# Two attention layers and a routed feed-forward on one core: values and turned probabilities in fp32, q halves placed by transfers, last stage spread over engines

## The chip, the cores and the metric

One core of a Trainium2 chip (trn2) runs the whole program in one launch. The metric is the device time in microseconds; the figure for a kernel is the median of its runs. Engines: TensorE (PE, with PEld for its weight loads), VectorE (DVE), ScalarE (ACT), GpSimd (POOL) and SyncE (SP), which issues most transfers. Line numbers, as L477, are those of the kernel before.

## The reference, cut to what matters

```
x, ctx: 64 sequences x 64 tokens x 128;  16 heads of 8 dimensions
x1 = x + cross_attention(norm(x), ctx)       # HID = 64 per head, causal, key mask, fp32
f  = self_attention_with_rope(norm(x1))      # h = layernorm(norm(x1) + f Wo + bo) * g1 + be1
p  = softmax(h Wg + bg); top 2 of 8 experts, renormalised
y  = sum over the two: p_e * (gelu(h W1_e + b1_e) W2_e + b2_e)
out = x1 + (layernorm(h + y) * g2 + be2)
```

All of it is fp32. In both attentions a head's output is softmax(scores) times the values of its 8 dimensions.

## The kernel before, in words

The 64 sequences are cut into 8 groups of 8 (GROUPS, NB), that is 512 tokens or 4 tiles of 128 a group. The program has four parts: the cross attention (phase x), the self attention (phase f), gate and table of the experts, and the experts with the last stage. x and f share one body each per engine (`pe_phase`, `act_phase`, `dve_phase`), looped over groups by `loop_groups`; a step b of a body is one sequence n with all 16 heads.

**One step.** TensorE writes the scores of sequence n+1 into one of two banks (L331, eight products of a stationary 128x128 q and 64 moving columns; in x a mask product L327 comes first). DVE takes the row maximum (L463) and subtracts it (L469, "shift"). ScalarE takes the exponential (L424). TensorE turns the probabilities (L342, four transposes), ScalarE copies them as fp16 (`act_pt_hi`, L429), DVE makes the fp16 rest (`dve_pt_lo`, L477), and TensorE multiplies with the values three steps late (`pe_values`, L357 to L359): for each of four pairs of heads hi x hi, hi x lo and lo x hi, 34 moving columns each. The output has both parities of heads in all rows, so only half of it is wanted. Every second step DVE takes the reciprocal of the sums (L484) and multiplies four quarters (L492) into heads by token.

**Order.** Each engine runs its own fixed program: TensorE in step b the products of values n-3, the scores n+1, the transposes n-1; ScalarE exp n, copy n-1; DVE maximum n, pt_lo n-2, shift n, heads. `prepare_ahead` adds one piece of the next group's work to each step: piece (b+3) mod 8, so pieces 0 to 2 run in steps 5 to 7 two groups ahead, and pieces 3 to 7 in steps 0 to 4 one group ahead. In x, k_lo (L1033) is in piece 1, the q product (L929) in piece 2, q_lo (L1036) in piece 3. In f the k products (L711, L712) are in piece 2, turned_k on DVE and the q products in piece 3, turned_q in piece 4, the value products (L718) and v_hi (L755) in piece 5, v_lo (L788) in piece 6, q_lo (L796) in piece 7.

**q through DRAM.** A score product takes two heads at once: q in `q_stack` has 4 strips of rows per part (hi, lo, hi), a half u of each strip for heads of one pair, and a zero where the other parity j stands. `by_parity` (L522) multiplies q_hi on ScalarE and q_lo on DVE with a column of zeros and ones for each j; in x ScalarE does the same with the constants (L1013). `sp_stacks` (L589) then writes q to DRAM (two writes of 256 KB) and reads it back in six transfers of 16 rows and 128 KB each (L618), in x also four of 2 rows (L623). It waits for the writes before the reads (L614), and TensorE waits for the reads before a group's first scores (L321). All of it is on the SP queue, behind the k writes and reads and, in x, the loads of ctx.

**Values.** In x GpSimd copies ctx to v_hi and subtracts to v_lo (L1062, L1064); in f ScalarE and DVE do (L755, L788).

**Last stage** (after the experts). SP loads the two expert rows of a group's tokens (L1418). DVE adds them and z (L1722, L1724), takes statistics; GpSimd adds the shift to the residual (L1818, skip) and then runs four small operations one behind the other (`pool_scales`, L537: variance plus eps, power, negative, centre); ScalarE normalises (L1459), DVE scales and adds (L1738, L1743), ScalarE issues the store (L1466). One group per parity buffer is in the pipeline.

The few lines that a sentence can't say:

```
ahead, parity = (g + 1, 1 - par) if b + EARLY < NB else (g + 2, par)        # L188
sp.wait_ge(p.kq_wr, 16 * p.writes * (g + 1))                                # L614
pe.wait_ge(p.kq_rd[par], of_parity(g, par, 16 * p.reads))                   # L321
```

## Time and profile before

| | |
|---|---|
| median of 3 runs | 878.99 us (877.31 to 881.84) |
| the profiled execution, its own time | 878.59 us |
| its span, first to last instruction | 876.6 us |
| mean granted clock of TensorE | 0.752 |
| busy: PE, DVE, ACT, POOL | 569.7, 599.1, 380.7, 331.8 us (65, 68, 43, 38%) |
| phase x, phase f | about 49 to 289 us, 289 to 552 us |
| gate and table, experts, last stage | 568 to 629, 629 to 824, 824 to 876 us |

The page gives busy time by engine, by slice of the span and by group of instructions. A clock of 1.00 is 2.4 GHz and 0.50 is 1.2 GHz; a value between is the mean over a stretch. A timeline row is a start in us, a duration in us, the engine and the line, and in square brackets the idle time of the engine before it with what ended it. In a row that merges several instructions (x8) the duration is from the first start to the last end. Instructions of DVE overlap their neighbours by some 0.08 us, so from start to start is less than a duration. A windows row gives the window, then for each engine busy us and the number of instructions.

### The profile page before, as it was taken

The page shows a single profiled execution, that of the slowest core. Times are in us where ns is not written, and L with a number is a line of the kernel's source. Part 1 is how long each engine was busy: PE and PEld are TensorE (multiplying, and loading weights), DVE is VectorE, ACT ScalarE, POOL GpSimd, SP SyncE. Part 2 cuts the span into 40 slices and gives each one's busy share as a digit, 9 for nine tenths or more (in the row PEclk, how much of TensorE's full clock was granted, in tenths as well). Part 3 has the DMA queues.
Part 4 walks back from the last instruction along what each step waited for, and adds up shares of the span by engine and source line. Part 5 has one row for each costly group of instructions (what it writes and reads, how often), then busy time and mean ns, then how long its engine had stood idle before and what let it go on. Part 6 is the DMA issues. An engine that isn't in the chain of part 4 may idle for free. (4 is left out here: it accounts for less than half of the span.)

```text
span 876.6 us, 19265 instructions
## 1 busy us (share of the span) xinstructions
PE 569.7 (65%) x5302; PEld 430.1 (49%) x5303; DVE 599.1 (68%) x1767; ACT 380.7 (43%) x868; POOL 331.8 (38%) x372
## 2 busy tenths in 40 slices
PE   2665777777876757667666757380288888899400
PEld 0633554555554535445445445280167677777300
DVE  6267988999888679888789788329534444344375
ACT  3044465554644424445355354221145555556233
POOL 7260222112220211333233311402877777734375
PEclk9976777877796857867767757555589999899855
DMA  6666554463403033132131240060222222212242
GB/s 132 122 158 119 116 120 96 96 104 78 86 14 78 31 60 88 36 61 76 27 78 62 28 98 1 7 219 19 59 74 78 78 70 79 75 52 53 74 136 84
DMA packets 67500, 68.33 MB, mean 78 GB/s; under 512 B 11784, under 2 KB 50253, under 8 KB 67431
## 3 DMA queue, kind: packets, MB, share of 16 engines
q1 hardware_dynamic: 58568, 56.35, 28.9%
q0 software_dynamic: 4640, 9.07, 2.9%
q10 hardware_dynamic: 4224, 2.10, 0.8%
q8 instruction: 32, 0.52, 0.3%
q14 instruction: 36, 0.29, 0.1%
HBM read 43.22 MB, written 24.78 MB: 78 GB/s over the span
## 5 line engine op out<-in xcount | busy, mean ns | idle before, releaser
L424 ACT ACTIVATE probs<-shifted 128x512 f32<-128x512 f32 x128 | 80.3, 628 | 183.1 <-DVE shifted L469 183.0
L342 PE MATMUL bank<-ident,probs 128*128 128x128 f32 x512 | 111.3, 356 | 10.6 <-ACT probs L424 9.3
L477 DVE TENSOR_TENSOR pt_lo<-bank,pt_hi 128x512 f16<-128x512 f32 x128 | 87.7, 685 | 28.7 <-ACT pt_hi L429 27.8
L463 DVE TENSOR_REDUCE row_max<-bank 128x8 f32<-128x512 f32 x128 | 87.0, 680 | 10.5 <-PE bank L331 9.1
L357 PE MATMUL bank<-v_hi,pt_hi 128*128 128x34 f16 x512 | 56.0, 187 | 55.3 <-DVE pt_lo L477 54.1
L1787 POOL DMA_INDIRECT y_rows<-y_out,dest x72 | 71.6, 994 | 50.6 <-DVE y_out L1707 36.7
L429 ACT ACTIVATE pt_hi<-bank 128x512 f16<-128x512 f32 x128 | 74.5, 582 | 33.0 <-PE bank L342 32.8
L1537 PE MATMUL bank<-w,hidden 128*128 x576 | 88.1, 300 | 0.8 <-DVE y_biased L1565 0.8
L357 PEld LDWEIGHTS bank<-v_hi,pt_hi 128*128 128x128 f16 x512 | 45.2, 102 | 88.2 <-DVE pt_lo L477 75.6
L1766 POOL DMA_INDIRECT sent_rows<-rows_out,slots_out x64 | 67.1, 1049 | 55.3 <-DVE slots_out L1625 36.1
L469 DVE TENSOR_TENSOR shifted<-bank,row_max 128x512 f32<-128x512 f32 x128 | 87.0, 679 | 0.1
L1527 PE MATMUL bank<-xe_hi,w_hi 128*128 128x128 f16 x288 | 67.5, 236 | 27.3 <-DVE xe_lo L1565 18.8
L1450 ACT ACTIVATE hidden<-bank,b 128x128 f32<-128x128 f32 x288 | 82.3, 368 | 2.5 <-PE bank L1527 0.8
L342 PEld LDWEIGHTS bank<-ident,probs 128*128 128x128 f32 x512 | 73.4, 180 | 17.1 <-ACT probs L424 16.8
L1537 PEld LDWEIGHTS bank<-w,hidden 128*128 128x128 f32 x576 | 75.8, 205 | 5.8 <-issue 1.3
L1441 ACT ACTIVATE xe_hi<-bank 128x128 f16<-128x128 f32 x72 | 20.0, 277 | 118.3 <-PE bank L1519 118.3
L1527 PE MATMUL bank<-xe_lo,w_hi 128*128 128x128 f16 x288 | 65.6, 230 | 0.0
L1527 PE MATMUL bank<-xe_hi,w_lo 128*128 128x128 f16 x288 | 65.4, 229 | 0.0
L492 DVE TENSOR_TENSOR heads_out<-bank,row_inv 64x64 f32<-64x64 f32 x256 | 56.9, 222 | 4.8
L358 PE MATMUL bank<-v_lo,pt_hi 128*128 128x34 f16 x512 | 54.1, 183 | 0.0
L359 PE MATMUL bank<-v_hi,pt_lo 128*128 128x34 f16 x512 | 54.0, 183 | 0.0
L1527 PEld LDWEIGHTS bank<-xe_hi,w_hi 128*128 x288 | 28.8, 100 | 47.8 <-issue 33.1
(230 smaller groups left out, 1308.8 us busy)
## 6 DMA issues: line engine op xcount, KB each, us to landing
q_stack<-dq SPq DMA_DIRECT2D x96, 128.0 KB, 4.5
xr<-sent_rows SPq DMA_DIRECT2D x72, 65.0 KB
ctx_dup<-in_ctx SPq DMA_DIRECT2D x16, 256.0 KB, 5.5
dq<-qj_hi SPq DMA_DIRECT2D x16, 256.0 KB, 2.0
dq<-qj_lo SPq DMA_DIRECT2D x16, 256.0 KB, 2.3
y_in<-y_rows SPq DMA_DIRECT2D x8, 512.0 KB, 3.3
k_stack_x<-dk SPq DMA_DIRECT2D x24, 128.0 KB
k_stack_f<-dk SPq DMA_DIRECT2D x24, 128.0 KB, 2.5
```

The costliest lines, as they stand in the source:

```text
L342: ins = nc.tensor.transpose(pt_bank[b % 2][:, T * P:(T + 1) * P], probs[b % 2][:, 2 * T:2 * T + 2, :], ident[:, :])
L357: nc.tensor.matmul(o, hi, vh, start=True, stop=False)
L424: nc.scalar.activation(probs[b % 2][:, :, :], shifted[b % 2][:, :, :], ACT.Exp).then_inc(p.exp, 1)
L429: nc.scalar.activation(pt_hi[b % 2][:, :], pt_bank[b % 2][:, :], ACT.Copy).then_inc(p.pt_hi, 1)
L463: nc.vector.tensor_reduce(row_max[:, b % 2, :], score_bank[b % 2][:, :].rearrange("p (k t) -> p k t", t=S), axis=AX.X, op=ALU.max).then_in ...
L469: nc.vector.tensor_tensor(shifted[b % 2][:, :, :], score_bank[b % 2][:, :].rearrange("p (k t) -> p k t", t=S), row_max[:, b % 2, :].unsque ...
L477: nc.vector.tensor_tensor(pt_lo[b % 2][:, :], pt_bank[b % 2][:, :], pt_hi[b % 2][:, :], ALU.subtract).then_inc(p.pt_lo, 1)
L1450: ins = nc.scalar.activation(hidden[q % 2][:, c * P:(c + 1) * P], h_bank[q % 2][:, c * P:(c + 1) * P], ACT.Gelu, bias=b1[:, :].rearrange(" ...
L1527: ins = nc.tensor.matmul(h_bank[q % 2][:, c * P:(c + 1) * P], w[:, :].rearrange("p (e f) -> p e f", e=E)[:, bass.ds(e, 1), c * P:(c + 1) * ...
L1537: ins = nc.tensor.matmul(y_bank[q % 2][:, 0:D], hidden[q % 2][:, c * P:(c + 1) * P], w2[:, :].rearrange("p (e f) -> p e f", e=E)[:, bass.d ...
L1766: pool.indirect_dma_start(sent_rows, bass.IndirectOffsetOnAxis(ap=slots_out[par][:, k:k + 1], axis=0), rows_out[par][:, k // TOP, k % TOP, ...
L1787: pool.indirect_dma_start(y_rows, bass.IndirectOffsetOnAxis(ap=dest[q % XBUF][:, :], axis=0), y_out[q % XBUF][:, :], None, bounds_check=NO ...
```

## The change

Values are kept in one fp32 tile `v`, each head followed by a column of ones, and the turned probabilities in one fp32 tile `pt_sb` that ScalarE copies; pt_lo, v_lo and their steps are gone. A step's product is eight fp32 matmuls, for each head pair and parity one, whose stationary operand has the 64 columns of one parity and whose output goes to the 64 rows of its sequence, so that heads come out by token; DVE multiplies them by the reciprocals in one instruction. `by_parity` and its ScalarE and DVE steps are gone: q_hi and q_lo go to DRAM as they are, and twelve reads of 8 rows place each parity's 64 columns of each sequence into `q_stack`, whose other halves stay zero from the start; the constants take four reads likewise. In the last stage GpSimd adds the two expert rows and takes the power, its other small operations go to DVE, the residual's shift is added by GpSimd during the experts, the pipeline is one group deeper, and the loops are written out.

```diff
-VW = 2 * HD + 1
+VW = HD + 1
...
-v_hi = [sba(f"v_hi{i}", [P, NB, H // 2, VW], F16) for i in range(2)]
-v_lo = [sba(f"v_lo{i}", [P, NB, H // 2, VW], F16) for i in range(2)]
+v = [sba(f"v{i}", [P, NB * STACKS, 2, 2, VW]) for i in range(2)]
...
-dq = [nc.dram_tensor(f"dq{i}", (2, P, 2 * TOK), F16, kind="Internal").ap() for i in range(2)]
+dq = [nc.dram_tensor(f"dq{i}", (2, STRIP, STACKS, TOK), F16, kind="Internal").ap() for i in range(2)]
 dk = [nc.dram_tensor(f"dk{i}", (2, P, TOK), F16, kind="Internal").ap() for i in range(2)]
-dc = [nc.dram_tensor(f"dc{i}", (2, H, 2 * TOK), F16, kind="Internal").ap() for i in range(2)]
+dc = [nc.dram_tensor(f"dc{i}", (4, 2, STACKS, TOK), F16, kind="Internal").ap() for i in range(2)]
...
-    pe.wait_ge(p.pt_lo, n + 1)
+    pe.wait_ge(p.pt_sb, n + 1)
     if b % 2 == 0:
         hold(pe, p.heads, n // 2 - 1 if isinstance(n, int) else g * TILES + (b // 2) - 1)
+    bb = b % 2
+    o = av_bank[(b // 2) % 2][S * bb:S * (bb + 1), 0:H * VW].rearrange("p (t u j w) -> p t j u w", t=STACKS, u=2, j=2)
     for T in range(STACKS):
-        o = av_bank[(b // 2) % 2][:, (b % 2) * 8 * VW + 2 * T * VW:(b % 2) * 8 * VW + 2 * (T + 1) * VW]
-        hi, lo = pt_hi[b % 2][:, T * P:(T + 1) * P], pt_lo[b % 2][:, T * P:(T + 1) * P]
-        vh, vl = v_hi[par][:, b, 2 * T:2 * T + 2, :], v_lo[par][:, b, 2 * T:2 * T + 2, :]
-        nc.tensor.matmul(o, hi, vh, start=True, stop=False)
-        nc.tensor.matmul(o, hi, vl, start=False, stop=False)
-        ins = nc.tensor.matmul(o, lo, vh, start=False, stop=True)
+        for j in range(2):
+            ins = nc.tensor.matmul(o[:, T, j, :, :], pt_sb[b % 2][:, T * P + j * S:T * P + (j + 1) * S],
+                                   v[par][:, b * STACKS + T, j, :, :], start=True, stop=True)
...
-def act_pt_hi(act, p, n, b):
+def act_pt(act, p, n, b):
     act.wait_ge(p.pt, n + 1)
     hold(act, p.av, n - 1)
-    nc.scalar.activation(pt_hi[b % 2][:, :], pt_bank[b % 2][:, :], ACT.Copy).then_inc(p.pt_hi, 1)
+    nc.scalar.activation(pt_sb[b % 2][:, :], pt_bank[b % 2][:, :], ACT.Copy).then_inc(p.pt_sb, 1)
...
-def dve_pt_lo(dve, p, n, b):
-    dve.wait_ge(p.pt_hi, n + 1)
-    hold(dve, p.av, n - 1)
-    nc.vector.tensor_tensor(pt_lo[b % 2][:, :], pt_bank[b % 2][:, :], pt_hi[b % 2][:, :],
-                            ALU.subtract).then_inc(p.pt_lo, 1)
 def dve_heads(dve, p, m, i, g, par):
     dve.wait_ge(p.av, 2 * (m + 1))
-    ps = av_bank[i % 2][:, 0:16 * VW].rearrange("p (q w) -> p q w", w=VW)
-    nc.vector.reciprocal(row_inv[:, i % 2, :], ps[:, :, 2 * HD]).then_inc(p.row_inv, 1)
+    ps = av_bank[i % 2][:, 0:H * VW].rearrange("p (h w) -> p h w", w=VW)
+    nc.vector.reciprocal(row_inv[:, i % 2, :], ps[:, :, HD]).then_inc(p.row_inv, 1)
     dve.wait_ge(p.row_inv, m + 1)
     if i == 0:
         hold(dve, p.outT_ps, g)
-    for bb in range(2):
-        for j in range(2):
-            rows = slice(S * j, S * (j + 1))
-            dst = heads_out[par][S * bb:S * (bb + 1), i, :].rearrange("p (k j d) -> p k j d", j=2, d=HD)[:, :, j, :]
-            ins = nc.vector.tensor_tensor(dst, ps[rows, 8 * bb:8 * bb + 8, HD * j:HD * (j + 1)],
-                                          row_inv[rows, i % 2, 8 * bb:8 * bb + 8].unsqueeze(2).broadcast_to([S, 8, HD]),
-                                          ALU.mult)
-    ins.then_inc(p.heads, 1)
+    nc.vector.tensor_tensor(heads_out[par][:, i, :].rearrange("p (h d) -> p h d", d=HD), ps[:, :, 0:HD],
+                            row_inv[:, i % 2, :].unsqueeze(2).broadcast_to([P, H, HD]), ALU.mult).then_inc(p.heads, 1)
...
-def by_parity(eng, p, g, multiply, dst, part):
-    hold(eng, p.kq_wr, 16 * p.writes * g)
-    for j in range(2):
-        ins = multiply(dst[:, :, j, :], part[:, :].rearrange("p (b s) -> p b s", s=S), parity[:, j:j + 1])
-    ins.then_inc(p.qj, 1)
...
-    sp.wait_ge(p.qj, 2 * (g + 1))
-    for c, part in enumerate((qj_hi, qj_lo)):
-        write(dq[par][c], part[:, :, :, :].rearrange("p b j s -> p (b j s)"))
+    sp.wait_ge(p.q_lo, g + 1)
+    for c, part in enumerate((q_hi, q_lo)):
+        write(dq[par][c].rearrange("q t n -> t q n"), part[:, :])
     if p.name == "x":
-        sp.wait_ge(const_j_done, 2 * (g + 1))
-        for c, part in enumerate((const_j_hi, const_j_lo)):
-            write(dc[par][c], part[:, :, :, :].rearrange("p b j s -> p (b j s)"))
+        sp.wait_ge(const_lo_done, g + 1)
+        for c, part in enumerate((const_hi, const_lo)):
+            write(dc[par][:, c].rearrange("r t n -> t r n"), part[:, :])
     sp.wait_ge(p.kq_wr, 16 * p.writes * (g + 1))
     for u in range(2):
-        half = slice(STRIP // 2 * u, STRIP // 2 * (u + 1))
-        for c, part in enumerate(Q_PARTS):
-            sp.dma_start(q_stack[par][STRIP * c + half.start:STRIP * c + half.stop, u, :, :],
-                         dq[par][part].rearrange("(t q) n -> q t n", t=STACKS)[half]).then_inc(p.kq_rd[par], 16)
-        if p.name == "x":
-            for c in range(2):
-                at = CONST_ROW + 4 * u + 2 * c
-                sp.dma_start(q_stack[par][at:at + 2, u, :, :],
-                             dc[par][c].rearrange("(t r) n -> r t n", t=STACKS)[2 * u:2 * u + 2]).then_inc(p.kq_rd[par], 16)
+        for j in range(2):
+            q_of = q_stack[par][:, u, :, :].rearrange("q t (b j s) -> q (t b) j s", j=2, s=S)[:, :, j, :]
+            rows = slice(HD * (2 * u + j), HD * (2 * u + j + 1))
+            for c, part in enumerate(Q_PARTS):
+                sp.dma_start(q_of[STRIP * c + rows.start:STRIP * c + rows.stop],
+                             dq[par][part][rows].rearrange("q t (b s) -> q (t b) s", s=S)).then_inc(p.kq_rd[par], 16)
+            if p.name == "x":
+                at = CONST_ROW + 4 * u + 2 * j
+                sp.dma_start(q_of[at:at + 2], dc[par][2 * u + j].rearrange("c t (b s) -> c (t b) s", s=S)).then_inc(p.kq_rd[par], 16)
...
+px.reads, px.writes, px.v_steps = 19, 6, 2
+pf.reads, pf.writes, pf.v_steps = 15, 4, 2
...
-    if step == 6:
-        hold(dve, pf.av, NB * (g - 1))
-        for half in range(2):
-            dve.wait_ge(pf.v_hi, 2 * g + half + 1)
-            for u in range(2):
-                ins = nc.vector.tensor_tensor(value_views(v_lo[par], half, u), value_ps(half, u),
-                                              value_views(v_hi[par], half, u), ALU.subtract)
-            ins.then_inc(pf.v, 1)
...
-            hi = v_hi[par][rows, :, :, 0:2 * HD].rearrange("p b (t u) w -> p b t u w", u=2)[:, :, :, u, :]
-            lo = v_lo[par][rows, :, :, 0:2 * HD].rearrange("p b (t u) w -> p b t u w", u=2)[:, :, :, u, :]
-            nc.gpsimd.tensor_copy(hi, src).then_inc(px.v, 1)
-            pool.wait_ge(px.v, px.v_steps * g + 2 * u + 1)
-            nc.gpsimd.tensor_tensor(lo, src, hi, ALU.subtract).then_inc(px.v, 1)
-            pool.wait_ge(px.v, px.v_steps * g + 2 * u + 2)
+            src = ctx_dup[par][rows, :, :].rearrange("p b (t u j w) -> p (b t) u j w", u=2, j=2, w=HD)[:, :, u, :, :]
+            nc.gpsimd.tensor_copy(v[par][rows, :, :, u, 0:HD], src).then_inc(px.v, 1)
+            pool.wait_ge(px.v, px.v_steps * g + u + 1)
...
+            for g in range(GROUPS):
+                hold(sp, pm.moe, g - 1)
...
+            def front(g):
                 dve.wait_ge(pm.moe0, g + 1)
-                add(moe[par][:, :, :], moe[par][:, :, :], group_tiles(zs, g)).then_inc(pm.moe, 1)
+                hold(dve, pm.result, g - 3)
+                add(moe[g % 4][:, :, :], y_in[g % 2][:, 0, :, :], group_tiles(zs, g)).then_inc(pm.moe, 1)
                 dve.wait_ge(pm.moe, g + 1)
                 for i in range(TILES):
-                    ins = nc.vector.bn_stats(stats_m[:, i, :], moe[par][:, i, :])
+                    ins = nc.vector.bn_stats(stats_m[:, i, :], moe[g % 4][:, i, :])
                 ins.then_inc(pm.stats, 1)
                 dve.wait_ge(pm.stats, g + 1)
-                dve.sem_inc(pm.passed, 1)
                 for i in range(TILES):
-                    ins = nc.vector.bn_aggr(mean_var_m[par][:, i, :], stats_m[:, i, :])
+                    ins = nc.vector.bn_aggr(mean_var_m[g % 2][:, i, :], stats_m[:, i, :])
                 ins.then_inc(pm.mean_var, 1)
-            def back(g, par):
+                dve.wait_ge(pm.mean_var, g + 1)
+                hold(dve, pm.rstd, g - 1)
+                nc.vector.tensor_scalar(var_eps_m[g % 2][:, :], mean_var_m[g % 2][:, :, 1], EPS, None, ALU.add).then_inc(pm.var_eps, 1)
+            def recenter(g):
+                dve.wait_ge(pm.rstd, g + 1)
+                hold(dve, pm.normed, g - 1)
+                nc.vector.scalar_tensor_tensor(center_m[g % 2][:, :], mean_var_m[g % 2][:, :, 0], -1.0, rstd_m[g % 2][:, :],
+                                               ALU.mult, ALU.mult).then_inc(pm.center, 1)
+            def back(g):
                 dve.wait_ge(pm.normed, g + 1)
-                add(moe[par][:, :, :], moe[par][:, :, :], gain2[:, :].unsqueeze(1).broadcast_to([P, TILES, D]),
+                add(moe[g % 4][:, :, :], moe[g % 4][:, :, :], gain2[:, :].unsqueeze(1).broadcast_to([P, TILES, D]),
                     ALU.mult).then_inc(pm.scaled, 1)
                 dve.wait_ge(pm.scaled, g + 1)
                 dve.wait_ge(pm.skip, g + 1)
-                hold(dve, pm.out[par], of_parity(g, par, 16) - 16)
-                add(result[par][:, :, :], moe[par][:, :, :], skip[par][:, :, :]).then_inc(pm.result, 1)
-            def add_up(g, par):
-                front(g, par)
-                if not first(g):
-                    back(g - 1, 1 - par)
-            for g in range(3):
-                add_up(g, g % 2)
-            with dve.Fori(0, GROUPS // 2 - 2) as i:
-                add_up(i * 2 + 3, 1)
-                add_up(i * 2 + 4, 0)
-            add_up(GROUPS - 1, 1)
-            back(GROUPS - 1, 1)
+                hold(dve, pm.out[g % 2], 16 * (g // 2))
+                add(result[g % 2][:, :, :], moe[g % 4][:, :, :], group_tiles(xa, g)).then_inc(pm.result, 1)
+            for g in range(GROUPS + 2):
+                if g < GROUPS:
+                    front(g)
+                if 1 <= g <= GROUPS:
+                    recenter(g - 1)
+                if g >= 2:
+                    back(g - 2)
...
+            for j in range((GROUPS - AHEAD + 1) * 8, E_TILES):
+                send_back(j, j % 8)
+                if j % 3 == 2 and g < GROUPS:
+                    nc.gpsimd.tensor_tensor(group_tiles(xa, g), group_tiles(xa, g),
+                                            shift2[:, :].unsqueeze(1).broadcast_to([P, TILES, D]), ALU.add).then_inc(pm.skip, 1)
+                    g += 1
+            assert g == GROUPS
+            def add_ys(g):
+                pool.wait_ge(pm.y_in[g % 2], 16 * (g // 2 + 1))
+                nc.gpsimd.tensor_tensor(y_in[g % 2][:, 0, :, :], y_in[g % 2][:, 0, :, :], y_in[g % 2][:, 1, :, :],
+                                        ALU.add).then_inc(pm.moe0, 1)
+            def scale_of(g):
+                pool.wait_ge(pm.var_eps, g + 1)
+                hold(pool, pm.normed, g - 1)
+                nc.gpsimd.tensor_tensor(rstd_m[g % 2][:, :], var_eps_m[g % 2][:, :], power_row[:, 0:TILES], ALU.pow).then_inc(pm.rstd, 1)
+            add_ys(0)
+            add_ys(1)
+            for g in range(GROUPS):
+                scale_of(g)
+                if g + 2 < GROUPS:
+                    add_ys(g + 2)
```

## Rows read from the trace of the kernel before

**Rows 1.** Windows: span, busy (x) of PE, PEld, DVE, ACT, POOL, clock, DMA share, GB/s.

```profile
107.09:244.47 137.38, 104.27 (x1087) 70.70 (x1084) 123.36 (x311) 75.90 (x134) 30.33 (x35) 0.75 0.47 94
342.34:512.46 170.12, 116.32 (x1161) 85.33 (x1160) 145.94 (x381) 81.03 (x150) 49.10 (x58) 0.72 0.27 59
825.00:876.60 51.60, 0.00 (x0) 0.00 (x0) 32.10 (x96) 13.17 (x32) 30.50 (x40) 0.50 0.39 122
```

**Rows 2.** The timeline of DVE in an x group: start us, us, engine, line, operation, tiles.

```profile
107.09 0.68 DVE L463 TENSOR_REDUCE row_max<-bank 128x8 f32<-128x512 f32 x1
107.69 0.68 DVE L477 TENSOR_TENSOR pt_lo<-bank,pt_hi 128x512 f16<-128x512 f32 x1
...
111.98 0.93 DVE L492 TENSOR_TENSOR heads_out<-bank,row_inv 64x64 f32<-64x64 f32 x4
...
114.27 0.59 DVE L535 TENSOR_SCALAR qj_lo<-q_lo,parity 128x512 f16<-128x512 f16 x2
```

**Rows 3.** The timeline of an f group, its write of q and its neighbour's scores.

```profile
409.85 0.34 SPq L592 DMA_DIRECT2D dq<-qj_hi  x1
...
412.57 2.66 SPq L618 DMA_DIRECT2D q_stack<-dq  x6
...
420.86 0.60 PE L331 MATMUL bank<-k_stack_f,q_stack 128*128 128x64 f16 x8 [2.75 <-DMA q_stack<-dq]
...
438.48 1.74 DVE L788 TENSOR_TENSOR v_lo<-bank,v_hi 64x256 f16<-64x256 f32 x4
...
444.89 0.34 SPq L592 DMA_DIRECT2D dq<-qj_hi  x1
```

**Rows 4.** DVE timeline of a step without pt_lo, and the group y_biased.

```profile
55.41 0.68 DVE L463 TENSOR_REDUCE row_max<-bank 128x8 f32<-128x512 f32 x1
56.12 0.69 DVE L469 TENSOR_TENSOR shifted<-bank,row_max 128x512 f32<-128x512 f32 x1
...
L1565 DVE TENSOR_TENSOR y_biased<-bank,b 128x128 f32<-128x128 f32 x72 | 21.0, 291 | 23.4 <-PE bank L1537 18.3 <-issue 1.1
```

**Rows 5.** TensorE timeline: transposes, products, gate products; window of the gate products.

```profile
190.37 1.09 PE L342 MATMUL bank<-ident,probs 128*128 128x128 f32 x4
...
194.02 0.19 PE L357 MATMUL bank<-v_hi,pt_hi 128*128 128x34 f16 x1
...
194.31 0.18 PE L359 MATMUL bank<-v_hi,pt_lo 128*128 128x34 f16 x1
...
194.78 0.63 PE L342 MATMUL bank<-ident,probs 128*128 128x128 f32 x4
...
201.72 0.21 PE L357 MATMUL bank<-v_hi,pt_hi 128*128 128x34 f16 x1 [0.23 <-DVE pt_lo L477]
...
202.05 0.19 PE L359 MATMUL bank<-v_hi,pt_lo 128*128 128x34 f16 x1
...
575.23 1.71 PE L1497 MATMUL bank<-wg,x1T 128*128 128x8 f32 x8
...
575.23:576.80 1.57, 1.57 (x10) 1.57 (x9) 0.43 (x1) 0.60 (x1) 0.00 (x0) 0.50 1.07 343
```

**Rows 6.** DMA: six q reads (GB/s in 40 slices, queue), three k reads, output queue.

```profile
GB/s 0 0 0 0 61 296 276 174 265 174 112 112 123 92 122 112 133 174 92 143 102 122 133 153 122 112 92 123 112 92 133 82 61 21 0 0 0 0 0 0
...
q1 hardware_dynamic: 480, 0.79, 73.1%
...
GB/s 0 0 0 0 0 0 0 0 0 0 0 0 28 140 168 238 252 281 253 239 225 182 210 281 323 281 253 323 239 210 281 323 239 169 168 42 0 28 14 0
...
q10 hardware_dynamic: 4224, 2.10, 0.8%
```

**Rows 7.** The timeline of POOL in the last stage.

```profile
835.34 1.27 POOL L1818 TENSOR_TENSOR skip<-xa,shift 128x512 f32<-128x512 f32 x1 [0.18 <-POOL center_m L544]
...
840.40 1.26 POOL L1818 TENSOR_TENSOR skip<-xa,shift 128x512 f32<-128x512 f32 x1 [0.52 <-POOL center_m L544]
...
842.52 1.36 POOL L544 TENSOR_TENSOR rstd_m<-var_eps_m,power_row 128x4 f32<-128x4 f32 x1 [0.18 <-POOL var_eps_m L544]
```

More of the change, by code:

```diff
@@ L278, in build @@
         q_lo = sba("q_lo", [P, TOK], F16)
-        qj_hi = sba("qj_hi", [P, NB, 2, S], F16)
-        qj_lo = sba("qj_lo", [P, NB, 2, S], F16)
-        parity = sba("parity", [P, 2])
         k_hi = sba("k_hi", [P, TOK], F16)
@@ L339, in pe_transpose @@
             pe.wait_ge(p.exp, n + 1)
-            hold(pe, p.pt_lo, n - 1)
+            hold(pe, p.pt_sb, n - 1)
             for T in range(STACKS):
@@ L567, in body @@
                     dve_max(dve, p, n, b)
-                    if not (first(g) and b < 2):
-                        dve_pt_lo(dve, p, n - 2, (b - 2) % NB)
                     dve_shift(dve, p, n, b)
@@ L640, in build @@
         pf.pe_prepare_after = pf.act_prepare_after = pf.dve_prepare_after = None
-        pf.reads, pf.writes, pf.v_steps = 9, 4, 2
+        pf.reads, pf.writes, pf.v_steps = 15, 4, 2
         pf.k_ps = sem("f_k_ps")
@@ L1810, in _ @@
                     arrive(GROUPS - 1, 1)
-                    with pool.Fori(0, BLOCKS - 1 - (GROUPS - AHEAD)) as i:
-                        for q in range(8):
-                            send_back((i + GROUPS - AHEAD + 1) * 8 + q, q)
-                    def skips(g, par):
-                        hold(pool, pm.result, g - 1)
-                        hold(pool, pm.rstd, g)
-                        nc.gpsimd.tensor_tensor(skip[par][:, :, :], group_tiles(xa, g),
-                                                shift2[:, :].unsqueeze(1).broadcast_to([P, TILES, D]), ALU.add).then_inc(pm.skip, 1)
-                        pool.wait_ge(pm.skip, g + 1)
-                        pool.wait_ge(pm.mean_var, g + 1)
-                        pass_alone(pool, pm)
-                        pool_scales(pool, pm, g, mean_var_m[par], var_eps_m, neg_rstd_m, rstd_m[par], center_m[par],
-                                    pm.var_eps, pm.rstd)
```

120 lines of the change are left out of this document (33 added, 87 removed).

## The prediction

> **What bounds the kernel now.** I first read the stretches of constant rhythm [rows 1]. Five groups of the first attention (x) take 137.38 us, 27.5 each; VectorE (DVE) is busy for 123.36 of it, TensorE for 104.27 at a mean granted clock of 0.75. Five groups of the second attention (f) take 170.12, 34.0 each; DVE is busy for 145.94, so a second wait hides there. The last stage takes 51.6 us, with neither DVE (32.10) nor GpSimd (POOL, 30.50) full. The two remaining parts, gate with table and experts, keep their program but for eight GpSimd additions; they are taken as equal.
>
> The DVE timeline of an x group [rows 2] shows whom the time goes to: row maximum and pt_lo start 0.60 us apart and the shift as far behind, eight times a group; four times a group the four quarter multiplications of the heads hold 0.93, and once the low half's parity product takes 0.59. In f the timeline of one group and its boundary [rows 3] shows the second wait: the parity products go to DRAM at 409.85, six reads are issued from 412.57, and TensorE starts the next group's scores at 420.86, after idling 2.75 for them. So an f group is a closed chain: from its first scores to the next write of q (420.86 to 444.89, 24.0 us), and from a write to the scores behind it (409.85 to 420.86, 11.0). Both are what the change touches, the first by what DVE and TensorE do in steps 0 to 4, the second by the transfers alone.
>
> **DVE, x.** Removed [rows 2]: eight pt_lo at 0.60 (4.8), qj_lo (0.59, of which 0.07 overlaps what follows), and in four head steps 0.93 becomes one multiplication of 128 elements from PSUM, for which the nearest row is y_biased, 0.29 [rows 4]: 2.6. Without pt_lo the shift waits for the maximum's end; steps that had no pt_lo yet show 0.71 instead of 0.60 [rows 4], so 0.9 comes back. DVE falls from 24.7 to 17.7 a group (4.8 + 0.5 + 2.6 - 0.9 = 7.0).
>
> **TensorE.** The twelve fp16 products of a step start within 0.33 us at the low clock level and 0.29 at the high one [rows 5]. They become eight fp32 products with a stationary operand of 64 columns, 18 columns moving. The nearest row is the gate's fp32 product: 128 columns loaded, 8 moving, eight of them in 1.71 us at a granted clock of 0.50, which is 1.2 GHz, 0.21 each [rows 5]. From above each costs that; from below only its moving columns, 18/128 of a transpose (four in 1.09 at 1.2 GHz, 0.63 at 2.4), some 0.04. I take half the gate's price, as half the columns are loaded: 0.86 a step at the low level and 0.43 at the high one, +0.53 and +0.15. The Trainium skill ("TensorE: Matmul & The Clock Gate", LDWEIGHTS) has load time scale with the stationary columns, not with their depth; no row here loads 64, and by it the sum stands, while at the gate's full price it would be the second rival's. An x group's whole issue time I count in moving columns: one cycle each in 16 bits, two in fp32, as the four transposes show. A step has 512 of the mask, 512 of the scores, 4 x 128 in fp32, and the products; the group adds 2560 in fp32 (transposes, w_score, w_const, projection). That is 20.6 us all at 1.2 GHz and 11.5 all at 2.4, and becomes 24.8 and 12.7: 18.8 at the present mean of 0.75. Two engines at 17.7 and 18.8 that feed each other through two-deep buffers do not reach 18.8; before, DVE's 24.7 gave 27.5, 2.8 more. I take 21.5, that is 6.1 less, in seven groups: **-43**.
>
> **Transfers.** This is the part that speaks against the change. A group's six q reads (16 rows each, pieces of 2 KB) become twelve (8 rows, pieces of 128 bytes): half the bytes, eight times the pieces. In x four reads of constants stay four. SyncE issues six in 2.66 us [rows 3], so twelve take 5.3, sixteen 7; each is one instruction of the SP queue, and nothing else of this group stands behind them there but, in x, the next ctx loads and k writes, due five steps later. The rate goes with the number of destination rows: reads of 16 rows run at about 112 GB/s, the k reads of 32 rows at about 240 [rows 6]. At 56 for 8 rows, 32 KB take 0.58 us and twelve take R = 7.0, as the six did. Pieces of 128 bytes are in no row. From below, R is the issue time, 5.3. From above: the output's 512-byte pieces take 27 ns on an engine (0.8% of sixteen engines' 876.6 us over 4224 packets, [rows 6]); at one row an engine 32 such are 0.86 a read, R = 10.4, and where rows share a path as the 2 KB pieces now do (245 ns each: 73.1% of sixteen engines' 8.03 us over 384), up to three times that, 30. I take 9, near the unshared end, since fewer bytes share the path. The Trainium skill ("DMA: Bandwidth & Descriptors", Why a DMA increments its semaphore by 16) spreads a DMA over the largest number up to 16 that divides both slowest dimensions: 8 engines for these reads, 4 for the q writes whose slow dimension is now 4; nothing shown splits a DMA by engine, and by it the writes would take longer than I put. Without it: writes with their landing take 2.7 now (409.85 to 412.57); they halve in bytes, from below 2.0 (two issues and a landing), and their DRAM side falls apart into pieces of 1 KB, from above as slow again, 5.4. I take 3.4.
>
> **f.** From the write of q to the scores: 3.4 + R + 0.6 = 13.0, against 11.0. From scores to write go the parity product (0.7), five pt_lo (3.0), three head steps (1.9) and v_lo (1.74, [rows 3]), 7.3; TensorE's products give back 1.9 over five steps (between 0.15 and 0.53 each). The two engines alternate there (k products, turned_k, q products, turned_q), so what either loses or gains counts nearly in full. 24.0 - 5.4 = 18.6. A group takes 31.6; the five measured ones mean 34.0, of which this one is the longest, so I take 31.6 against 34.0 and leave the group's excess of 1 us as a reserve for waits that I don't see; eight: **-19**. DVE's own work in that time loses three pt_lo and a good half of a head step, about 2.5 us, while the transfers gain 2: it no longer covers them, and that is what is late next.
>
> **x, the same chain.** q_lo comes in step 0, about 4.5 us after the group's first scores (a maximum and shift, a head step, q_lo), and the next scores are due in step 7. 4.5 + 5 (writes, constants) + R + 1.3 + 0.6 = 20.4: just covered at R = 9, binding above 10.
>
> **Last stage.** GpSimd runs skip (1.27), then four small operations in turn of which the power takes 1.36, and DVE and ScalarE wait for its end: skips start 5.06 us apart [rows 7]. It keeps one addition of 1.27 and the power, 2.6 and two waits; the small ones go to DVE, which is busy 32.10/8 = 4.0 a group [rows 1] and loses one addition of about 0.7 for two tiny ones of about 0.1 each. DVE becomes the bound with 3.5 and some 0.4 of waits, 3.9 a group, 1.2 less in seven, while the pipeline a stage deeper costs little at either end: **-9**. The eight additions moved into the expert stage are put between y_rows sends; 1.26 every third tile lies in POOL's idle time there, and would cost up to 10 us in all if it did not.
>
> **Elsewhere.** SyncE's longer list of reads before the first groups and at the passage from x to f: **+4**. ScalarE loses the parity products and POOL x's v_lo, both beside DVE, and the copy of the turned probabilities stays one copy: nothing, and if DVE no longer covers them they are gone all the same. Sum: -43 - 19 - 9 + 4 = -67 from the profiled execution's 878.6 (0.4 below the median, the same for this purpose), **812 us**. Half a per cent, 4.4 us, is about what can be told from no change.
>
> **Rivals.**
> (1) Small pieces set the rhythm: slower. Per group f gains 11.4 - R and x, once bound, 16.1 - R; with the fixed 5 us gained the change pays until R = 14. At R = 18 (1.5 us a read) f loses 54, x 13: about 940 us. For: pieces far below any in the attention, 8 rows only. Against: small packets are short in the trace where they occur, and the bytes halve. The Trainium skill (same page, Specifications) says that DMA below 512 B does a read-modify-write; no run here shows it, and doubling R to 18 by it is this rival. Chance 0.16, of which 0.03 ends within half a per cent of no change.
> (2) TensorE sets it: 64-column loads cost as much as 128-column ones, or the clock stays low. A step costs +1.38 (low) or +0.57 (high), an x group takes TensorE 16 to 32, mean 24; x gains 22, f 8, the stage 9: 843. Chance 0.17. The gate stage speaks for it: TensorE worked without a gap there, on such small products between transposes, and the window [rows 5] still shows 0.50.
> (3) It goes better: denser work brings the clock to 2.4 GHz and R to 6. x 19.5, f 27.5: about 770. Chance 0.15.
> (4) The parts don't add because another wait appears, such as GpSimd's additions in the expert stage or values(n-3) behind exp on ScalarE: 830 at most 860. Chance 0.07.
> The forecast has 0.45. Range 775 to 860: it takes in (2), (4) and most of (3), and leaves out (1) and the tail of (3), 0.2. Faster 0.82, same 0.03, slower 0.15.
>
> **What would show it.** Right: DVE about 18 us busy in an x group of 20 to 23, q_stack's reads over in 9 to 11 us after issue, f groups of 30 to 33 with TensorE waiting 3 to 5 for q_stack, last stage groups of 3.9. Wrong: DMA share near full between issue and scores with f groups over 34 (1); values' products over 0.2 us apart at 1.2 GHz (2); y_rows sends that wait for POOL's own additions late in the experts (4).

## The result: 0.9% slower

The kernel after the change takes 886.35 us (median of 15 runs) beside 879.73 us before: 1.0088 of the time, 95% interval 1.0068 to 1.0108. Forecast were 812 us, range 775 to 860. The profiled execution takes 889.5 us, its span is 886.6 (before 878.6 and 876.6). Its page, in parts: span, busy time, DMA, and three costly groups. Views and pitches below are of one profiled execution a kernel, which is the longest of its runs for e1 (828.3 us), e3 (901.9) and e7 (860.5), while the medians compared are of all runs.

```profile
span 886.6 us, 19569 instructions
...
PE 609.7 (69%) x5814; PEld 482.5 (54%) x5815; DVE 471.3 (53%) x1391; ACT 346.0 (39%) x804; POOL 310.0 (35%) x338
...
DMA packets 111547, 57.34 MB, mean 65 GB/s; under 512 B 62232, under 2 KB 105053, under 8 KB 111479
...
L351 PE MATMUL bank<-v,pt_sb 128*64 128x18 f32 x2048 | 153.1, 220 | 0.0
...
L325 PE MATMUL bank<-k_stack_f,q_stack 128*128 128x64 f16 x512 | 29.0, 205 | 65.1 <-DMA q_stack<-dq 63.7
...
L321 PE MATMUL bank<-mask_rows,mask_pick 65*128 65x512 bf16 (+1 forms) x64 | 26.6, 416 | 42.7 <-DMA q_stack<-dc 41.8
```

VectorE has lost 128 us of work and the kernel is no shorter: TensorE now waits 63.7 us for the q rows in f and 41.8 for the constants in x. The windows of constant rhythm (three x groups, four f groups, the last stage; columns as in [rows 1]) answer to [rows 1].

```profile
108.80:185.00 76.20, 66.49 (x757) 50.66 (x756) 51.92 (x121) 37.35 (x63) 11.35 (x15) 0.90 0.37 88
385.60:536.50 150.90, 101.53 (x1054) 78.94 (x1054) 78.21 (x189) 58.60 (x111) 38.82 (x45) 0.79 0.25 36
847.00:886.00 39.00, 0.00 (x0) 0.00 (x0) 29.20 (x104) 13.18 (x32) 21.57 (x16) 0.50 0.51 162
```

An x group takes 25.4 us for 27.5 before, with DVE at 17.3; an f group takes 37.7 for 34.0, and DVE is busy for half of it. Cut at the first row maxima of the groups, at the first xe_hi, the last y_rows send and the end, the spans compare so:

```
stretch                                    before   after   change   forecast
start to second x group                      79.3    83.3     +4.0
second to last x group                      168.8   155.8    -13.0
last x group to first f group                41.0    38.2     -2.8    -39 (first three)
first to last f group                       235.0   259.2    +24.2
last f group, gate, table to first xe_hi    101.7   106.7     +5.0    -19 (these two)
experts, to the last y_rows send            197.8   201.5     +3.7      0
last stage                                   53.0    41.9    -11.1     -9
sum                                         876.6   886.6    +10.0    -67
```

Where f's time went, on the queue of SyncE and on TensorE (the timeline of one f group after, beside [rows 3]):

```profile
442.84 0.57 SPq L553 DMA_DIRECT2D dq<-q_hi  x1
443.45 0.53 SPq L553 DMA_DIRECT2D dq<-q_lo  x1
447.64 8.47 SPq L581 DMA_DIRECT2D q_stack<-dq  x12
...
460.83 0.60 PE L325 MATMUL bank<-k_stack_f,q_stack 128*128 128x64 f16 x8 [7.79 <-DMA q_stack<-dq]
```

The writes take 4.8 us to land (2.7 before), the twelve reads are issued in 8.47 us, 0.71 each (six at 0.44 before), and from the first issue to the scores it is 13.2 us (8.3 before). So write to scores is 18.0 us instead of 11.0; over five groups 17.6. In x the same list is longer by four constants' reads and by what SyncE does besides:

```profile
140.46 0.57 SPq L553 DMA_DIRECT2D dq<-q_lo  x1
...
145.02 2.13 SPq L581 DMA_DIRECT2D q_stack<-dq  x3
147.19 0.61 SPq L585 DMA_DIRECT2D q_stack<-dc  x1
...
155.44 0.61 SPq L585 DMA_DIRECT2D q_stack<-dc  x1
156.97 1.46 SPq L1010 DMA_DIRECT2D ctx_dup<-in_ctx  x2
158.63 0.47 SPq L1013 DMA_DIRECT2D ctxT<-in_ctxT  x1
159.31 0.35 SPq L553 DMA_DIRECT2D dk<-k_hi  x1
...
163.49 1.27 SPq L566 DMA_DIRECT2D k_stack_x<-dk  x3
165.94 0.62 SPq L553 DMA_DIRECT2D dq<-q_hi  x1
```

Sixteen reads are issued in 11.0 us; then come ctx, the k writes, their landing, the k reads, and 1.2 us after these the next q write. With the landings that it waits for, this list leaves only some 1 to 2 us of a group free (the group shown takes 26.2 us from write to write, the mean is 25.3).

### The profile page after: what moved, and what is told of

Read it like the earlier page. It is cut to its first block and busy times, and to the rows that moved or that the text cites. A ratio compares the mean times of both kernels' runs of the same rounds, so it can differ in the third digit from the quotient of the medians.

```text
span 886.6 us, 19569 instructions
## 1 busy us (share of the span) xinstructions
PE 609.7 (69%) x5814; PEld 482.5 (54%) x5815; DVE 471.3 (53%) x1391; ACT 346.0 (39%) x804; POOL 310.0 (35%) x338
## 5 line engine op out<-in xcount | busy, mean ns | idle before, releaser
L351 PEld LDWEIGHTS bank<-v,pt_sb 128*64 128x64 f32 x2048 | 140.4, 148 | 43.0 <-issue 40.6
L351 PE MATMUL bank<-v,pt_sb 128*64 128x18 f32 x2048 | 153.1, 220 | 0.0
L422 ACT ACTIVATE pt_sb<-bank 128x512 f32<-128x512 f32 x128 | 75.9, 593 | 181.5 <-PE bank L336 181.5
L336 PE MATMUL bank<-ident,probs 128*128 128x128 f32 x512 | 91.7, 308 | 1.8 <-ACT probs L417 1.8
L1450 PEld LDWEIGHTS bank<-w,hidden 128*128 128x128 f32 x576 | 73.0, 198 | 6.3 <-issue 1.4
L325 PE MATMUL bank<-k_stack_f,q_stack 128*128 128x64 f16 x512 | 29.0, 205 | 65.1 <-DMA q_stack<-dq 63.7
L336 PEld LDWEIGHTS bank<-ident,probs 128*128 128x128 f32 x512 | 61.3, 156 | 2.3 <-ACT probs L417 2.2
L325 PEld LDWEIGHTS bank<-k_stack_f,q_stack 128*128 128x128 f16 x512 | 21.1, 104 | 69.0 <-DMA q_stack<-dq 33.7
L321 PE MATMUL bank<-mask_rows,mask_pick 65*128 65x512 bf16 (+1 forms) x64 | 26.6, 416 | 42.7 <-DMA q_stack<-dc 41.8
L991 POOL COPY v<-ctx_dup 64x512 f32<-64x512 f32 x16 | 10.4, 648 | 115.8 <-PE bank L351 113.6
```

The lines of the kernel that those rows point to most:

```text
L325: ins = nc.tensor.matmul(ps[:, k * S:(k + 1) * S], q_stack[par][:, u, T, 2 * b * S:2 * (b + 1) * S], p.k_stack[par][:, T, b * S:(b + 1) * ...
L336: ins = nc.tensor.transpose(pt_bank[b % 2][:, T * P:(T + 1) * P], probs[b % 2][:, 2 * T:2 * T + 2, :], ident[:, :])
L351: ins = nc.tensor.matmul(o[:, T, j, :, :], pt_sb[b % 2][:, T * P + j * S:T * P + (j + 1) * S], v[par][:, b * STACKS + T, j, :, :], start=T ...
L422: nc.scalar.activation(pt_sb[b % 2][:, :], pt_bank[b % 2][:, :], ACT.Copy).then_inc(p.pt_sb, 1)
L1450: ins = nc.tensor.matmul(y_bank[q % 2][:, 0:D], hidden[q % 2][:, c * P:(c + 1) * P], w2[:, :].rearrange("p (e f) -> p e f", e=E)[:, bass.d ...
```

## Experiments

Each was run beside the kernel before on the same chip; ratios are against it. "x" and "f" are the mean pitch of six groups each. For the third to seventh f group, "w to s" is the mean from a group's q write to its scores, and "A" the mean from the scores of the group before to that write.

```
kernel                              us       ratio (95%)               x     f   w to s   A
before                                                               28.1  34.2   10.8  23.3
after                             886.4   1.0088 (1.0068 to 1.0108)  26.0  37.6   17.6  19.8
e1 old q path                     821.7   0.9344 (0.9302 to 0.9386)  24.6  31.4   11.0  20.7
e2 before + new q path            928.6   1.0591 (1.0556 to 1.0626)  27.5  39.4   16.9  22.5
e3 after, old last stage          898.8   1.0212 (1.0170 to 1.0254)  26.2  36.9
e4 e1, twelve reads               864.6   0.9860 (0.9824 to 0.9897)  26.0  34.1   13.9  20.3
e5 after, six reads (q incomplete) 825.9  one run                    21.6  34.1   13.6  20.8
e6 after, two queues              926.0   1.0547 (1.0503 to 1.0591)  31.0  35.7   16.7  19.8
e7 after, one step earlier        852.5   0.9658 (0.9618 to 0.9698)  26.4  32.0   17.8  14.3
e8 e1, one step earlier           804.1   0.9149 (0.9109 to 0.9188)  21.0  30.1   16.7  14.3
e9 after, x product ahead         891.7   1.0166 (1.0098 to 1.0233)  26.9  37.5
e10 e1, x product ahead           843.0   0.9611 (0.9549 to 0.9672)  27.4  31.7
e11 after, waits filled           872.4   0.9927 (0.9895 to 0.9958)  25.2  36.4   18.8  18.2
e12 e8, rstd ahead                791.2   0.8968 (0.8928 to 0.9008)  21.0  28.0   13.6  14.7
```

**e1, the change without its q path.**

```
- sp.wait_ge(p.q_lo, g + 1); write(dq[par][c].rearrange("q t n -> t q n"), part)   # q_hi, q_lo
- twelve reads of 8 rows, one per (u, j, part)
+ sp.wait_ge(p.qj, 2 * (g + 1)); write(dq[par][c], part)                           # qj_hi, qj_lo
+ six reads of 16 rows, one per (u, part)
```

> The kernel after the change, with the q path of before: halves masked by parity on ScalarE and VectorE, four writes, six q reads of 16 rows. Theory (the longer way of the q rows is what was lost): in the second attention stage write to scores is 11 us again instead of 18.0, the group 31 to 32 us instead of 37.7; in the first one the group is 22 to 23 us instead of 25.3; together 810 to 830 us. Rival (TensorE, with the fp32 products in 64 columns, sets both stages): the groups stay at 37 and 25 us and the time within 1% of the kernel after the change.

As the theory had it: w to s is 11.0 again, f 31.4, x 24.6, 6.6% less than before. The rest of the change is worth 58 us; beside it the q path costs 66 (1.0088 - 0.9344 of 880). The windows of two x groups in a row show what is next:

```profile
98.00:120.00 22.00, 21.00 (x262) 16.66 (x263) 17.82 (x42) 15.83 (x28) 3.80 (x5) 1.00 0.74 138
120.00:149.00 29.00, 28.58 (x255) 23.10 (x253) 18.08 (x42) 16.02 (x28) 3.79 (x5) 0.68 0.63 125
```

TensorE is busy for 95 to 99% of both, and its clock makes the one 22 us and the other 29. So rival (2)'s engine, TensorE, is the bound of x as soon as the transfers are out of the way.

**e2, the q path alone.** The kernel before with the other half of that diff.

> The kernel before, with the new way of the q rows and nothing else of the change. Theory: write to scores in the second attention stage goes from 11 to 18 us and the group from 34.0 to 39 to 41 us, since the masks saved give back about 1 us; in the first one VectorE still needs some 26 us and SyncE 24.3, so 27 to 29 us; in all 915 to 940 us. Rival (the transfers are hidden behind the rest, and the loss came with the products or the last stage): 875 to 890 us.

928.6 us, inside the theory's range: the q path alone costs 50 us, 5.2 of them in each f group.

**e3, the last stage.** All edits of the last stage undone, the eight skip additions on GpSimd with them.

> The kernel after the change with the last stage of before: no additions on GpSimd, skip additions back in the last stage. If the last stage's gain is real and the skip additions between the experts' tiles cost nothing, this is slower than the kernel after by 8 x 1.5 = 12 us (898 us). If those additions delay the experts' stage, part of that comes back there and the difference is under 8 us.

1.0212 for 1.0088, some 11 us: the gain is real. From the last y_rows send to the end it is 52.8 us with the old stage and 41.9 with the new one; a group takes some 5.2 and 3.5 us. The experts take 199.9 us without the moved additions and 201.5 with them, but kernels with the same expert program have 197.6 (e6) to 202.2 (e7): a cost of the additions does not stand out of that spread.

**e4, the number of reads.** In e1, each read of 16 rows is split:

```
+ for j in range(2):
+     rows = slice(half.start + HD * j, half.start + HD * (j + 1))
```

> The kernel of e1 with each of the six q reads split into two of 8 rows, pieces still 2 KB: as many issues per group as in the kernel after. If the number of reads sets their price: issues of 0.7 us each, 8.5 us for twelve, write to scores 16 to 18 us, group near 37 us. If the small pieces do: issues stay near 0.44 us each (5.3 us for twelve), write to scores 13 to 14 us, group 33 to 35 us, time 15 to 25 us above e1.

```profile
430.08 0.33 SPq L571 DMA_DIRECT2D dq<-qj_hi  x1
430.45 0.43 SPq L571 DMA_DIRECT2D dq<-qj_lo  x1
432.78 4.12 SPq L599 DMA_DIRECT2D q_stack<-dq  x12
```

Twelve reads of 8 rows in whole pieces are issued in 4.1 us, 0.34 each, so it is not the count that makes 0.7. The group is in the second branch's range, but the time is 43 us above e1, not 15 to 25: the same bytes in twice the reads also land later (first issue to scores 11.3 us for 8.0 in e1), and x loses too, which I had left out. The DMA view shows the reason: while reads of 8 rows run, 51.4% of sixteen engines are busy (434 to 443 us), while reads of 16 rows run, 99.0% (e1, 406 to 411). So the number of rows in a read counts too, and with pieces of 2 KB it is the engines that set the landing.

**e5, the same small pieces in six reads.**

```
- twelve reads of 8 rows, into the j halves
+ six reads of 16 rows (both j), all into half 0
```

> The kernel after, with each pair of q reads (the rows of both parities) joined into one of 16 rows that lands in the halves of one parity only: as many pieces of 128 bytes as in the kernel after, in six reads instead of twelve. It leaves out the rows of the other parity's halves, so half of the scores' terms, and the experts get other tokens: it is read up to the end of the second attention stage only. If the issues on SyncE's queue set the transfer: 6 x 0.7 = 4.2 us instead of 8.4, write to scores 13 to 14 us instead of 17.6, group 33 to 34 us instead of 37.6. If the small pieces set it: the pieces take their 10 us all the same, write to scores 17 us, group 37 us.

```profile
391.61 0.56 SPq L553 DMA_DIRECT2D dq<-q_hi  x1
392.21 0.56 SPq L553 DMA_DIRECT2D dq<-q_lo  x1
396.42 3.95 SPq L580 DMA_DIRECT2D q_stack<-dq  x6
```

3072 pieces of 128 bytes as in the kernel after, and w to s is 13.6 us for 17.6, 4.0 less, with 4.5 us of issues gone. This kernel leaves out half of the scores' terms, so only x and f are read. From one issue to the next it is 0.66 us for 512 pieces, in the kernel after 0.71 for 256, and 0.65 for the constants' 64. So the issue's price goes neither with the pieces nor with the rows, but with the form: rows that fall apart into small pieces. And x, with its chain and SyncE's list both shorter, runs at 21.6 us.

e5 alone doesn't separate the issues from the width, since its reads also have 16 rows for 8; and from 398 to 404 us it keeps sixteen engines 97.9% busy, so once the issues are halved it is the pieces that set the rest. The x groups separate them: in the kernel after, sixteen engines are 24.8% busy while the sixteen reads run (145 to 158.5 us). In e6 below two queues issue the same reads, 8 rows each, from 193.01 on. The first 9.1 us from the first issue, e6 (193.01 to 202.1) and then the kernel after (145.02 to 154.1):

```profile
DMA packets 3763, 0.60 MB, mean 66 GB/s; under 512 B 3432, under 2 KB 3763, under 8 KB 3763
...
DMA packets 2509, 0.33 MB, mean 36 GB/s; under 512 B 2508, under 2 KB 2508, under 8 KB 2508
```

All 3432 small packets are under way in e6 and 2508 in the kernel after, so in x it is the issues. In f the kernel after has 64.8% (449 to 459 us), so there the pieces may hold a smaller part.

**e6, two queues.** ScalarE issues one half's reads, in step 2 of x and step 6 of f.

> The kernel after, with the reads of one half (six q reads, in the first stage two const reads too) issued by ScalarE once the writes have landed. If the issues set the transfer: 4.2 us of them in each queue, write to scores 13 to 14 us, second stage 33 to 34 us a group; first stage 21 to 23 us (SyncE's list falls from 24.3 to 19 us); time 835 to 850 us. If the small pieces set it: both stages as in the kernel after, 880 to 890 us, or slower, as ScalarE pays 4 us of issues a group.

A miss. In x the queues did work side by side (eight reads each, both from 193.01, in 6.3 us and less), but ScalarE had to wait and issue between two exponentials. The timeline of ScalarE in an x group:

```profile
191.69 0.60 ACT L422 ACTIVATE pt_sb<-bank 128x512 f32<-128x512 f32 x1
193.01 2.07 ACTq L590 DMA_DIRECT2D q_stack<-dq  x3
...
197.99 0.66 ACTq L594 DMA_DIRECT2D q_stack<-dc  x1
198.81 0.63 ACT L417 ACTIVATE probs<-shifted 128x512 f32<-128x512 f32 x1 [6.53 <-issue]
```

The next exponential starts after 6.5 us of idle, and every engine follows: x takes 31 us. In f w to s falls by 0.9 only: ScalarE's six reads start at 450.86, 3.4 us behind SyncE's at 447.48, as its program has normedT ahead of them, which waits for TensorE until 450.77. So f was no test of two queues side by side. The Trainium skill ("DMA: Bandwidth & Descriptors", Issuing engines are not separate DMA queues) has a second issuing engine save issue time alone; it did save it here, and on an engine within the softmax the price was higher.

**e7, one step earlier.**

```
- EARLY = 3
+ EARLY = 4
```

and the old group's transposes, projection and residual a step earlier with it.

> The kernel after, with the preparation of the next group (and the old group's last projection) one step earlier in every engine's program; transfers as they are. Theory (a closed chain from the scores of a group over the next q product and the transfers to the next scores): in the second stage the q product no longer waits a step behind, the group falls from 37.6 to 33 to 34 us; in the first one the q product leaves the chain and SyncE's 24.3 us of issues remain, so 24 to 25 us; 850 to 860 us in all. Rival (the groups are set by one engine's work): no change, 880 to 890 us.

The q product now follows the scores at once: A falls from 19.8 to 14.3 us, w to s stays at 17.8, f falls by as much as A. That the chain is closed over these two terms is shown. In x the pitch was 21 us for some groups and 34 for others, 26.4 in the mean, not 24 to 25; e9 and e11 bear on that.

**e8, both.**

> Both e1 and e7: q path of before, preparation one step earlier. Theory: second stage 27 to 29 us a group instead of 31.4, the first one 22 to 24 us instead of 24.6; 785 to 805 us, faster than all others. Rival (e1 is limited by TensorE in both stages): 815 to 825 us as e1.

8.5% less than before. x runs at 20.85 us a group at the full clock of 2.4 GHz, where 22 to 24 was put; in f w to s is no longer a transfer (the reads have landed early), and TensorE's longest wait is 5.8 us for normed, whose rstd GpSimd computes behind two scaling operations of 1.26 us. f fell by 1.3 us only, not by 2.4 to 4.4.

**e9 and e10, one product moved.** In step 7 of x TensorE makes the products with w_score and w_const ahead of the next group's first scores:

```
+ if b == NB - 1 and p.name == "x":
+     prepare_ahead(p.pe_prepare, ...)        # before pe_scores of the next group
```

> The kernel after, with one thing moved: in the first stage's last step TensorE makes the product for the next q ahead of the next group's first scores instead of behind them. Theory: scores to write falls from 7.3 us to 3 us or less, so the closed chain of 25.3 us is gone, but SyncE's list of 24.3 us per group is next: 24.3 to 24.8 us a group, second stage unchanged, 3 to 7 us less than the kernel after in all. Rival (TensorE's work or the steps behind the scores set this stage): 25.3 us as before. Rival (chain only, SyncE's issues don't bound): 21 to 22 us a group, 25 us less in all.

> The kernel of e1 with the same move. Here SyncE's list is short (3.8 us of q and const reads instead of 11.0), so if the chain held e1's first stage at 24.6 us, it falls to 21 to 22 us (e8 had 20.9), 15 to 20 us less than e1: 802 to 808 us. Rival (TensorE's clock and work hold it): 24 us a group, 820 us.

Both misses. The chain did shorten where it could be seen: two of five groups in e9 have 3.4 us from scores to write and a pitch of 21.3. But then come groups of 34 us. The windows of three groups in a row, then clock, DMA share and GB/s:

```profile
118.50:139.80 21.30, 20.34 (x254) 16.14 (x253) 17.29 (x40) 12.12 (x21) 3.78 (x5) 1.00 0.22 36
139.80:165.40 25.60, 20.35 (x252) 16.14 (x252) 17.30 (x40) 12.11 (x21) 3.80 (x5) 0.94 0.37 86
165.40:199.60 34.20, 34.16 (x252) 27.45 (x252) 17.85 (x40) 12.12 (x21) 3.79 (x5) 0.55 0.41 106
```

The same 252 products take 20.35 us at 0.94 and fill 34.2 at 0.55, and the slow group begins behind a wait of 5.3 us for the constants. That wait is SyncE's list, as the theory had it: the q writes of e9 at 146.48 and 171.97 follow the end of the k reads by 0.05 us each, 24.6 and 25.5 us after the write before, while TensorE had needed 21.3 for its group. In e10 the groups alternate between 21.8 us at a clock of 1.00 and 29.6 at 0.71, in e1 between 22 and 29; there no wait of more than 1.2 us stands in the slow group, and the fast one before it has the same wait, so what lowers the clock there stays open. What the move gave, SyncE's list and the clock took back in e9, the clock in e10.

**e11, the waits filled.** Ahead of a group's first scores TensorE makes products that are overwritten:

```
+ for _ in range(20 if p.name == "x" else 32):
+     nc.tensor.matmul(ps[:, 0:P], ident[:, :], ident[:, :], start=True, stop=True)
```

> The kernel after, where TensorE makes products that nobody uses (128x128, 20 in the first stage, 32 in the second, per group) while it waits for the q rows; they are overwritten. Theory (after each wait of 8 us TensorE runs at 1.2 GHz for some microseconds, which lengthens scores to write): the second stage's group falls from 37.6 to 34.5 to 36 us and its clock rises from 0.79 to over 0.9, write to scores stays 17.6 us; 10 to 25 us less in all. Rival (the clock's lower stretches lie beside the transfers and cost nothing, or the extra products come in the way): the same time as the kernel after or up to 10 us more.

14 us less than the kernel after, by idle work alone: 0.7% under the kernel before. The mean clock is 0.87 for 0.79, an x group has 1.00 for 0.90; A falls to 18.2, but w to s rises by 1.2, so f gains 1.2 us where 1.6 to 3.1 had been put. In the one looked at, the 32 products take 9.3 us (406.49 to 415.80), the scores follow at once, and write to scores is 19.4: there were more of them than the wait had room for. x is flat at 24.66 in four groups, and there SyncE's queue has no gap left between the k reads and the next q write:

```profile
162.02 1.27 SPq L569 DMA_DIRECT2D k_stack_x<-dk  x3
163.33 0.62 SPq L556 DMA_DIRECT2D dq<-q_hi  x1
```

So in the kernel after, x is held by the chain, about 25.3 us, and just below it stands SyncE's list with 24.66.

**e12, the best version.** e8 with the order of two calls on GpSimd exchanged:

```
+ if exists(g + 2): pool_rstd(pool, pf, g + 2)
  if not (isinstance(g, int) and g < 2): pool_f_scale(pool, g - 2)
- if exists(g + 2): pool_rstd(pool, pf, g + 2)
```

> The kernel of e8, with GpSimd computing the next group's rstd ahead of the two scaling operations of the group before (2 x 1.26 us) in the second stage; in e8 TensorE's longest wait there is 5.8 us for the normalised rows that wait for that rstd. Theory: this wait falls by 3 to 4 us, the second stage from 30 us a group to 25 to 27 us (its groups at the full clock took 25.7), 20 to 35 us less than e8: 770 to 785 us. Rival (the scaling's results are what the stage waits for next): 29 us a group, 795 to 800 us.

791.2 us, 10.3% less than before, 13 less than e8; the wait for normed falls from 5.8 to 0.6 at most, f to 28.0 where I had put 25 to 27. TensorE, at a granted clock of 0.87 to 0.90, is busy for 91 to 95% of f (29.88 of 32 us in one window): it is the bound now.

## Why the prediction was wrong

The direction was wrong, and it was the transfers that turned it; a second term, TensorE's products, was undersized as well and hidden behind them.

**R (x and f), the term that failed.** The prediction took twelve or sixteen issues at the 0.44 us of [rows 3], called that the lower bound, and looked for the upper one in the rate at which pieces drain. It took 9 us between 7.0 and 10.4. Measured are 12.6 from first issue to landing in f, and the twelve issues alone take 8.4 (put: 5.3), the sixteen of x 11.0 (put: 7): a duration of another form of the same instruction had been used as a floor. The rate was the smaller matter: with the issues halved, the same pieces took 8.0 to 8.9 us from first issue to scores (e5, on reads of 16 rows), pieces of 2 KB 8.0 (e1).

**Writes, 3.4 us.** Measured 4.8 in f, near the upper bound of 5.4. The DMA view of the 3.3 us in which they run shows why:

```profile
DMA packets 264, 0.26 MB, mean 79 GB/s; under 512 B 8, under 2 KB 264, under 8 KB 264
...
q1 hardware_dynamic: 264, 0.26, 25.5%
```

A share of 25.5% of sixteen engines is four of them. That is the width which the Trainium skill gives by the rule cited in the prediction ("DMA: Bandwidth & Descriptors", Why a DMA increments its semaphore by 16), and the eight small packets are two writes' four semaphore updates each. The prediction left it out of the sum.

**x, start of the chain, 4.5 us.** q_lo was counted by DVE's own work behind the first scores. But the product with w_score stands behind the next group's first scores in TensorE's program, in step 7, and then q_hi and q_lo follow on two engines: 6.5 to 7.6 us from scores to write, 7.2 in the mean. The kernel before has 6.9 there (scores at 163.2, write at 170.1), so it could have been read. With w to s of 18.1 the chain is about 25.3. The rule "just covered at R = 9, binding above 10" held; what was put in did not.

**TensorE's products, +0.53 and +0.15 a step.** The gate row of [rows 5] has x8 for a group of four tiles: an fp32 product is two rows, and I read it as one. Per row the price was nearly right (0.107 and 0.054 us put, 0.114 and 0.065 measured), but a step's eight products have sixteen (x2048 in the page for 128 steps):

```profile
192.52 1.11 PE L351 MATMUL bank<-v,pt_sb 128*64 128x18 f32 x16
193.56 0.39 PE L321 MATMUL bank<-mask_rows,mask_pick 65*128 x1
```

1.04 us to the next product at 2.4 GHz and, in e9's slow group, 1.82 at 1.2, for 0.43 and 0.86 forecast. That is a little above rival (2)'s price (1.71 and 0.86 a step), reached in another way. So TensorE has more to do in an x group than DVE with its 17.3 us (forecast 17.7): 20.85 a group at the full clock (e8), 34.2 at 0.55 (e9). The forecast of 21.5 was undersized for the clock that it assumed.

**f, scores to write, 18.6 us.** Measured 19.8: five steps of these products are 3 to 5 us more than forecast, of which other work covers a part, and behind each wait of 8 us TensorE starts at 1.2 GHz (1.92 and 1.76 us for the two k products, where e8's products of the same shape took 1.02 at the full clock); e11, with the clock kept up, has 18.2. "What is late next", the transfers, was named rightly.

**Last f group, +5.0, and experts, +3.7.** Neither was priced. In its last group nothing is prepared, and its steps take 3.27 us each. e2, with the old products, has 102.0 us in this stretch like the kernel before, e1 106.7 like the kernel after: it goes with the values' part, and fits the price of its products. The experts' 3.7 us are not explained: with the same expert program the traces have 197.6 to 202.2 us.

**Last stage, -9.** Measured -11.1: DVE is the bound, as forecast, but with 29.2/8 = 3.65 us of work a group and, from 862.60 to 876.73, groups 3.53 us apart without a wait, where 3.9 was put.

**The rivals.** (1) had the sign, the place and the wait, but its mechanism, slow small pieces, is not what holds x (24.8% of sixteen engines busy) and in f at most a part. Its break-even at R = 14 was too high, for at 12.6 the kernel lost already (and R = 18 would by its own terms cost f 53, (18 - 11.4) x 8, not 54): the writes, the chain's start and the products had used up the margin. (2) is what bounds e1 in x and e12 in f.

## What to carry to other kernels

Before work is exchanged for DMAs, price their issue in the form that they will have, and count the engines that each can use: on a queue inside a closed chain both count in full. Where the transfer for a group starts behind another group's scores, starting it a step earlier gained 34 us here (e7), and 18 on top of e1 (e8). Count how many rows of the trace one operation makes before its price is taken from them, and look at a wait twice: for its length, and for the clock behind it.

## What the runs showed of the hardware

- A read's issue on SyncE took 0.27 us for 2 rows of whole 2 KB pieces, 0.30 for 8 and 0.40 to 0.43 for 16, but 0.61, 0.66 and 0.62 for 2, 8 and 16 rows in 32 pieces of 128 bytes each: 64 pieces cost as much as 512, so it is the form that costs.
- Reads of 8 rows in 2 KB pieces kept 51.4% of sixteen engines busy (e4), reads of 16 rows 99.0% (e1).
- In the kernel after, packets of 128 bytes held an engine for 33 ns each on average in f (64.8% of sixteen engines' 10 us over 3167 packets) and 16 in x (24.8% of their 13.5 us over 3440), for the 245 ns of 2 KB before. In f eight times the packets for half the bytes need about the same engine time (3072 x 33 ns = 101 us, 384 x 245 ns = 94 us). The Trainium skill ("DMA: Bandwidth & Descriptors", Specifications) has a read-modify-write below 512 bytes; no doubling of the transfer came of it in e5.
- Products that nobody uses gave back 14 us through the clock (e11), while in e1 and e10 the clock was low in every second x group, with no wait over 1.2 us in the one looked at (e10): why is open.
